# Node scales from two stacked passes of 512 rows, transposed on VectorE, and the bias as one stacked pass

### What does this kernel compute?

```python
# x: (8192, 128), adj: (8192, 8192), W1: (128, 16), W2: (16, 128, 128), b: (16, 128), all float32
node = x @ W1                                   # 16 scales for each node
hw = jnp.einsum('nc,kcf->nkf', x, W2)
mix = jnp.einsum('nk,nkf->nf', node, hw)
y = jax.nn.relu(adj @ mix + node @ b)
s = x + y
out = (s - mean(s)) / sqrt(var(s) + 1e-5)       # over the last axis
```

### Which lines change?

The node product is turned round. W1 arrives tiled eight times along its columns, as four groups of 32 rows of the result, in each the rounded W1 (16) and its rest (16); it is the stationary operand of two passes over 512 nodes, with the rounded x and its rest, into one PSUM bank. The rows of the result are then the scales by W1's two parts, repeated in all four groups. VectorE transposes 32x32 blocks, one instruction for each group of rows, and adds the two parts to give node with nodes on the partitions. A ScalarE copy and a VectorE subtraction on the upper half of the partitions split the same bank into nT; one pass of nT against b, stacked likewise, adds the bias at any visit of a block, and bias_unit picks a unit for each block. The second load of x, the product W1 @ b and W1T go. The scales of a half are made two steps later than before.

```diff
-        x_last = sb("x_last", [P, XR, ROWS])
+        fin = sb("fin", [P, 2, ROWS])
+        y_sb = sb("y_sb", [P, 2, QT, F])
...
-        w1_sb = sb("w1_sb", [P, K])
-        w1T_sb = sb("w1T_sb", [K, P])
-        b_sb = sb("b_sb", [K, F])
-        wb = sb("wb", [P, F])
+        w1_sb = sb("w1_sb", [P, P // SQ, 2, K])
+        w1_hl = sb("w1_hl", [P, P // SQ, 2, K], F32R)
+        b_sb = sb("b_sb", [P, F])
+        b_hl = sb("b_hl", [P, F], F32R)
+        nT = sb("nT", [P, NR, ROWS], F32R)
+        parts = sb("parts", [P, HT, 2, K])
...
-        node_ps = [bank[7][:, HT * K * h:HT * K * (h + 1)] for h in range(2)]
-        wb_ps = bank[7][:, 2 * P:3 * P]
...
+        def bias_unit(h):
+            u = h
+            while u < 8 * h - LEAD + 4:
+                u += NB
+            return u
+        bias_at = {bias_unit(h): h for h in range(HALVES)}
+        bias_order = sorted(bias_at)
+        def bias_count(h):
+            return bias_order.index(bias_unit(h)) + 1
...
+            sp.dma_start(w1_sb[:], W1.rearrange("c (i s k) -> c i s k", s=2, k=K)).then_inc(w1_in, 16)
             load_x(0)
-            sp.dma_start(w1_sb[:], W1).then_inc(w1_in, 16)
...
-            def copy_node(h):
+            def hi_of_node(h):
                 act.wait_ge(node_done, h + 1)
-                if h >= 2:
-                    act.wait_ge(scaled_done, KA * HT * (h - 1))
-                    act.wait_ge(added, KV * HT * (h - 1))
-                nc.scalar.copy(node[:, h % 2].rearrange("p t k -> p (t k)"), node_ps[h % 2]).then_inc(node_copied, 1)
+                if h >= NR:
+                    act.wait_ge(b_used, bias_count(h - NR))
+                nc.scalar.copy(nT[:, h % NR], node_ps[:]).then_inc(nT_hi_done, 1)
             def scale_bank(tile, q):
                 h = tile // HT
                 if tile % HT == 0 and q == 0:
-                    act.wait_ge(node_copied, h + 1)
+                    act.wait_ge(node_ready, h + 1)
...
-                if j % 8 == 6 and 1 <= (j + 2) // 8 < HALVES:
-                    copy_node((j + 2) // 8)
+                if j % 8 == 7 and 1 <= (j + 1) // 8 < HALVES:
+                    hi_of_node((j + 1) // 8)
...
+            def node_scales(h):
+                dve.wait_ge(node_done, h + 1)
+                dve.wait_ge(nT_hi_done, h + 1)
+                if h >= 1:
+                    dve.wait_ge(node_ready, h)
+                if h >= 2:
+                    dve.wait_ge(scaled_done, KA * HT * (h - 1))
+                    dve.wait_ge(added, KV * HT * (h - 1))
+                turned_node = node_ps[:].rearrange("p (t i n) -> p i t n", t=HT, i=P // SQ)
+                for i in range(P // SQ):
+                    rows = slice(SQ * i, SQ * (i + 1))
+                    nc.vector.transpose(parts[rows].rearrange("p t s k -> p t (s k)"), turned_node[rows, i]
+                                        ).then_inc(node_turned, 1)
+                dve.wait_ge(node_turned, P // SQ * (h + 1))
+                nc.vector.tensor_tensor(node[:, h % 2], parts[:, :, 0], parts[:, :, 1], ALU.add
+                                        ).then_inc(node_ready, 1)
+                nc.vector.tensor_tensor(nT[P // 2:, h % NR], node_ps[P // 2:], nT[P // 2:, h % NR], ALU.subtract
+                                        ).then_inc(nT_lo_done, 1)
...
+            node_scales(0)
+            dve.wait_ge(b_hi_done, 1)
+            for i in (1, 3):
+                rows = slice(SQ * i, SQ * (i + 1))
+                nc.vector.tensor_tensor(b_hl[rows], b_sb[rows], b_hl[rows], ALU.subtract).then_inc(b_lo_done, 1)
             for j in range(LEAD - 2):
                 mix_step(j)
                 mix_end(j)
+                if j % 8 == 7:
+                    node_scales((j + 1) // 8)
...
             def make_node(h):
-                pe.wait_ge(x_in[h % 2], 16 * (h // 2 + 1))
+                pe.wait_ge(xT_hi_done, h + 1)
+                pe.wait_ge(xT_lo_done, h + 1)
                 if h >= 1:
-                    pe.wait_ge(node_copied, h)
-                for t in range(HT):
-                    ins = nc.tensor.matmul(node_ps[h % 2][:, K * t:K * (t + 1)], xT[:, h % 2, P * t:P * (t + 1)],
-                                           w1_sb[:], start=True, stop=True)
-                ins.then_inc(node_done, 1)
+                    pe.wait_ge(nT_hi_done, h)
+                    pe.wait_ge(nT_lo_done, h)
+                    pe.wait_ge(node_turned, P // SQ * h)
+                w1 = w1_hl[:].rearrange("p i s k -> p (i s k)")
+                nc.tensor.matmul(node_ps[:], w1, xT_lo[:, h % 2], start=True, stop=False)
+                nc.tensor.matmul(node_ps[:], w1, xT_hi[:, h % 2], start=False, stop=True).then_inc(node_done, 1)
...
-                if j % 8 == 4 and 1 <= (j + 4) // 8 < HALVES:
-                    make_node((j + 4) // 8)
+                if j % 8 == 6 and 1 <= (j + 2) // 8 < HALVES:
+                    make_node((j + 2) // 8)
...
-            def bias_term(e):
-                if e == 0:
-                    pe.wait_ge(wb_copied, 1)
-                pe.wait_ge(xl_in[e % XR], 16 * (e // XR + 1))
-                nc.tensor.matmul(acc[(LAST + e) % ACCS][:], wb[:], x_last[:, e % XR], start=False, stop=False
-                                 ).then_inc(b_used, 1)
+            def bias_term(u):
+                h = bias_at[u]
+                if u == bias_order[0]:
+                    pe.wait_ge(b_hi_done, 1)
+                    pe.wait_ge(b_lo_done, 2)
+                pe.wait_ge(nT_hi_done, h + 1)
+                pe.wait_ge(nT_lo_done, h + 1)
+                nc.tensor.matmul(acc[u % ACCS][:], b_hl[:], nT[:, h % NR], start=False, stop=False).then_inc(b_used, 1)
...
-                if u == LAST - 3:
-                    pe.wait_ge(node_copied, HALVES)
-                    pe.wait_ge(w1T_in, 16)
-                    pe.wait_ge(b_in, 16)
-                    nc.tensor.matmul(wb_ps, w1T_sb[:], b_sb[:], start=True, stop=True).then_inc(wb_done, 1)
                 pair(u, 1)
-                if c == CH - 1:
-                    bias_term(blk)
-                    if blk >= 2:
-                        turn(blk - 2)
+                if u in bias_at:
+                    bias_term(u)
+                if c == CH - 1 and blk >= 2:
+                    turn(blk - 2)
...
-        "W1": L0_gnn_W1,
-        "W1T": L0_gnn_W1.T,
+        "W1": np.tile(L0_gnn_W1, (1, P // K)),
         "W2": L0_gnn_W2.transpose(1, 0, 2).reshape(D, K * F),
-        "b": L0_gnn_b,
+        "b": np.tile(L0_gnn_b, (P // K, 1)),
```

More of the change, by code:

```diff
@@ L21, with graph_norm_kernel @@
 XR = 4
+NR = 3
+SQ = 32
 LEAD = 22
 EPS = 1e-05
-def graph_norm_kernel(nc, xT_d, xrow_d, adj_d, W1, W1T, W2, b, out):
+def graph_norm_kernel(nc, xT_d, xrow_d, adj_d, W1, W2, b, out):
     CH, NB = adj_d.shape[0], adj_d.shape[1]
-    K = W1.shape[1]
-    F = W2.shape[1] // K
+    F = b.shape[1]
+    K = W2.shape[1] // F
     KB = 512 // F
@@ L42, in graph_norm_kernel @@
     LAST = UNITS - NB
-    assert F == P and KB == 4 and KA == 8 and KV == 8
+    assert F == P and KB == 4 and KA == 8 and KV == 8 and 2 * K == SQ
     with ExitStack() as ctx:
@@ L78, in graph_norm_kernel @@
         eps_sb = sb("eps_sb", [P, 1])
-        fin = sb("fin", [P, 2, ROWS])
-        y_sb = sb("y_sb", [P, 2, QT, F])
         o_sb = sb("o_sb", [P, 2, QT, F])
@@ L90, in graph_norm_kernel @@
         prod = bank[2:6]
-        node_ps = [bank[7][:, HT * K * h:HT * K * (h + 1)] for h in range(2)]
-        wb_ps = bank[7][:, 2 * P:3 * P]
+        node_ps = bank[7]
         turned = [bank[2], bank[3]]
@@ L96, in graph_norm_kernel @@
         w1_in = sem("w1_in")
-        w1T_in = sem("w1T_in")
         b_in = sem("b_in")
@@ L101, in graph_norm_kernel @@
         ident_set = sem("ident_set")
+        w1_hi_done = sem("w1_hi_done")
+        w1_lo_done = sem("w1_lo_done")
+        b_hi_done = sem("b_hi_done")
+        b_lo_done = sem("b_lo_done")
         w2_hi_done = sem("w2_hi_done")
@@ L106, in graph_norm_kernel @@
         node_done = sem("node_done")
-        node_copied = sem("node_copied")
+        nT_hi_done = sem("nT_hi_done")
+        nT_lo_done = sem("nT_lo_done")
+        node_turned = sem("node_turned")
+        node_ready = sem("node_ready")
         prod_done = sem("prod_done")
@@ L119, in graph_norm_kernel @@
         drained = sem("drained")
-        wb_done = sem("wb_done")
-        wb_copied = sem("wb_copied")
         b_used = sem("b_used")
         xb_in = [sem(f"xb_in{s}") for s in range(XR)]
-        xl_in = [sem(f"xl_in{s}") for s in range(XR)]
         o_turned = sem("o_turned")
@@ L167, in load_adj @@
                 sp.dma_start(a_ring[:, i % AR], adj_d[c, blk, i % 2]).then_inc(a_in[i % AR], 16)
[L169 to L175, removed]
             def load_rows(e):
@@ L190, in _ @@
             load_x(1)
-            sp.dma_start(w1T_sb[:], W1T).then_inc(w1T_in, 16)
             sp.dma_start(b_sb[:], b).then_inc(b_in, 16)
@@ L202, in _ @@
                     e = u - LAST
```

(20 more changed lines are left out.)

### What did one profiled run look like?

How to read it: one execution, slowest core, us unless ns; L and a number is a source line. 1 busy time by engine, 2 the same in 40 slices (tenths; PEclk the granted TensorE clock), 3 DMA queues, 4 the chain that set the end, 5 groups by cost and what they waited for, 6 DMA issues and landing times.

```text
span 951.6 us, 12731 instructions
## 1 busy us (share of the span) xinstructions
PE 916.0 (96%) x4066; PEld 748.0 (79%) x4066; DVE 909.0 (96%) x1396; ACT 708.5 (74%) x1159; POOL 257.7 (27%) x167
## 2 busy tenths in 40 slices
PE   6999999999999999999999999999999999999991
PEld 5778888888888888888888888888888888777660
DVE  4799999999999999999999999999999999989994
ACT  6787777777777777777777777777777777677764
POOL 4754435232322322232132223213222222000000
PEclk9999999999999999999999999999999999999995
DMA  8079898888888887988888888888878889999941
GB/s 343 23 281 325 297 323 311 325 300 320 312 307 306 316 309 293 318 315 306 303 310 312 297 320 314 306 304 306 310 293 320 309 311 336 414 412 352 376 163 66
DMA packets 46930, 287.11 MB, mean 302 GB/s; under 512 B 5360, under 2 KB 5392, under 8 KB 14096
## 3 DMA queue, kind: packets, MB, share of 16 engines
q1 hardware_dynamic: 44560, 282.11, 80.9%
q10 hardware_dynamic: 2304, 4.20, 1.2%
HBM read 282.09 MB, written 4.19 MB: 301 GB/s over the span
## 4 chain that ended last, share of the span: by engine, by line
PE 87%; DVE 4%; issue 3%; ACT 2%; POOL 2%; DMA 1%; SPq 0%; DVEq 0%; ACTq 0%; POOLq 0%
PE bank L590 23%; PE bank L591 23%; PE bank L595 23%; PE bank L561 5%; PE bank L562 5%; PE bank L563 5%; ACT o_sb L338 2%; DVE lo_ring L393 2%; POOL scaled L232 1%; PE bank L537 1%; DVE stats L472 1%; PE bank L605 1%; POOL folded_sum L237 1%; DMA scaled<-W 1%; ACT scaled L290 0%
## 5 line engine op out<-in xcount | busy, mean ns | idle before, releaser
L322 ACT CAST hi_ring<-a_ring 128x1024 fp32r<-128x1024 f32 x512 | 535.8, 1058 | 193.8 <-PE bank L595 193.7
L393 DVE TENSOR_TENSOR lo_ring<-a_ring,hi_ring 128x1024 fp32r<-128x1024 f32 x512 | 639.0, 1283 | 1.6 <-ACT hi_ring L322 1.5
L590 PE MATMUL bank<-hi_ring,mix_lo 128*128 128x512 f32 x1024 | 402.4, 393 | 0.2 <-POOL mix_lo L244 0.2
L591 PE MATMUL bank<-hi_ring,mix_hi 128*128 128x512 f32 x1024 | 398.9, 390 | 0.0
L595 PE MATMUL bank<-lo_ring,mix_hi 128*128 128x512 f32 x1024 | 316.3, 390 | 4.7 <-DVE lo_ring L393 4.6
L232 POOL TENSOR_TENSOR scaled<-scaled 128x512 f32<-128x512 f32 x64 | 105.2, 1644 | 523.5 <-ACT scaled L290 310.3
L595 PEld LDWEIGHTS bank<-lo_ring,mix_hi 128*128 128x128 f32 x1024 | 191.5, 188 | 48.1 <-DVE lo_ring L393 8.2
L590 PEld LDWEIGHTS bank<-hi_ring,mix_lo 128*128 128x128 f32 x1024 | 192.3, 188 | 40.5 <-POOL mix_lo L244 0.7
L591 PEld LDWEIGHTS bank<-hi_ring,mix_hi 128*128 128x128 f32 x1024 | 192.3, 188 | 39.6 <-issue 0.5
L290 ACT ACTIVATE scaled<-bank,node 128x128 f32<-128x128 f32 x512 | 145.3, 368 | 8.9 <-PE bank L563 7.5
L412 DVE SCALAR_TENSOR_TENSOR part<-bank,node,part 128x128 f32<-128x128 f32 x384 | 108.7, 335 | 0.6 <-PE bank L563 0.6
(11 more groups left out here) (33 smaller groups left out, 218.4 us busy)
## 6 DMA issues: line engine op xcount, KB each, us to landing
a_ring<-adj SPq DMA_DIRECT2D x256, 1024.0 KB, 4.8
xT<-x_cols SPq DMA_DIRECT2D x16, 256.0 KB, 5.0
x_last<-x_cols SPq DMA_DIRECT2D x16, 256.0 KB, 9.0
x_blk<-x_rows SPq DMA_DIRECT2D x16, 256.0 KB, 7.4
out<-o_sb ACTq DMA_DIRECT2D x16, 256.0 KB, 3.9
scaled<-W SPq DMA_DIRECT2D x4, 256.0 KB, 4.6
w_sb<-W SPq DMA_DIRECT2D x1, 8.0 KB, 2.4
w1T_sb<-W1T SPq DMA_DIRECT2D x1, 8.0 KB, 5.3
```

The costliest lines, as they stand in the source:

```text
L322: nc.scalar.copy(hi_ring[:, g % RING], a_ring[:, i % AR, 2 * (pr % 2):2 * (pr % 2) + 2]).then_inc(hi_done, 1)
L393: nc.vector.tensor_tensor(lo_ring[:, g % RING], a_ring[:, i % AR, 2 * (pr % 2):2 * (pr % 2) + 2], hi_ring[:, g % RING], ALU.subtract).then ...
L590: nc.tensor.matmul(sums, mix_lo[:, c % 2, t], hi_ring[:, s, n], start=(t == 0), stop=False)
L591: nc.tensor.matmul(sums, mix_hi[:, c % 2, t], hi_ring[:, s, n], start=False, stop=False)
```

### How fast was the old version?

| | |
|---|---|
| time of the profiled execution | 953.59 us |
| its span | 951.6 us |
| PE busy | 916.0 us (96%) |
| DVE busy | 909.0 us (96%) |
| ACT busy | 708.5 us (74%) |
| POOL busy | 257.7 us (27%) |
| granted TensorE clock | 0.99 |
| HBM read | 282.09 MB |
| PE, DVE busy from 840 to 860 us | 20.00 of 20; 16.37 of 20 |
| PE, DVE busy from 880 to 900 us | 18.16 of 20; 17.87 of 20 |
| lines of the chain | L590, L591, L595 23% each; L561, L562, L563 5% each; L605 1%; L537 1% |

### Faster or slower?

Change in run time: +3.0%.

| | before | after |
|---|---|---|
| median of the timed runs | 954.03 us | 982.94 us |
| ratio after / before | | 1.0305 (95% interval 1.0292 to 1.0318) |
| span of the profiled execution | 951.6 us | 980.4 us |

What follows compares the result with a forecast made beforehand. TensorE was taken to set the pace, only just ahead of VectorE. TensorE's 9 us less, about 3 us given back by VectorE and 2 to 3 us at the start made net 4 us less: 950.5 us, from 944 to 960.

Steps and rivals of the forecast that it cites:

- TensorE sets the pace in the middle, only just: Away from the two ends: TensorE sets the pace, with TensorE and VectorE both busy throughout from 200 to 400 us.
- TensorE's saving is 9 us: TensorE: node passes save 5.4 us, bias leaving the last sixteen units near 7, added bias passes cost 3.7; sum 9 less.
- VectorE's added work is 1.9 us: VectorE, each half: four transposes at 0.26 us, the sum of the parts and a 0.6 us subtraction, near 1.9 us.
- VectorE had 1.7 us of room in eight units: VectorE does two units in 13.17 us, ScalarE needs 13.60; 1.7 us left in eight units, part taken by GpSimd's bursts.
- only 3 us are given back: VectorE goes from a little room to none and gives back about 3 us of TensorE's gain.
- 13.60 us of the ring: Time ScalarE, tied to TensorE by the ring, needs for two units, 103.77 to 117.37 us.
- the scales come later at the start, 2 to 3 us: Ahead of the first unit: first scales wait for a wider copy and the VectorE chain, costing another 2 to 3 us.
- The other side that was named: VectorE's 1.9 us meets no room, TensorE waits for lo_ring: 0.6 us per period, about 961 us; chance of slower 0.28.

### Why was the prediction wrong?

The prediction was 950.5 us, 4 us faster, with a range to 960 us; measured were 982.94 us, 28.9 us slower. The main cause: the change puts 2.35 us of work on VectorE in each period of eight units (the units between the scales of one half chunk and the next), in a stretch where VectorE was full already, and TensorE then waits for lo_ring. With that work alone put on the kernel before, on spare data that nobody waits for, the kernel took 992.8 us (ratio 1.0415); with the TensorE part of the change alone it took 947.6 us. Below, the middle is the stretch from the first finished unit to the last 16 units, and holds 13 of the 16 halves; a burst is three lo_ring subtractions in a row.

- **That TensorE sets the pace in the middle, only just: right, and its last two words decided.** The period of eight units was 55.36 us before, with both engines busy throughout; it is 57.19 us after.
- **That TensorE's saving is 9 us: the mechanism right, the size not reached.** With the TensorE part alone the kernel was 6.0 us faster. The last 16 units, where the float32 bias pass had stood, gave 4.1 us where near 7 were expected; no engine waits for a transfer there, so that x is no longer loaded a second time explains none of it. The middle gave 2.5 us, where the smaller node product less the bias passes moved there makes 1.7 (5.4 less 3.7), and 1.4 us went at the start.
- **That VectorE's added work is 1.9 us: too low.** Four transposes take 1.34 us where 1.04 was reckoned from the multiply-adds, the subtraction 0.7 in place of 0.6, and the whole group 2.35 us.
- **That VectorE had 1.7 us of room in eight units, part of it taken by GpSimd, so that only 3 us are given back: this is the step that failed.** There was no such room. The new instructions take VectorE 28.1 us in the middle, and the middle is 29.0 us longer than with TensorE's part alone, 26.5 us longer than before. The 1.7 us came from two units between 101 and 115 us, done in 13.17 us against 13.60 us of the ring. Those two units hold no burst in which GpSimd makes the rests of x and of the mix, and there is one in every period: three lo_ring subtractions take 5.07 us there (from 426.19 us in the kernel before) in place of 3.48 us. Four times 13.17 us and this burst's 1.6 us are 54.3 us of the 55.36. Much of the rest is that in most pairs of units a single lo_ring subtraction took 1.5 to 1.7 us beside GpSimd's fold, where those two units have 1.28.
- **What fills VectorE is its standing still beside GpSimd.** With GpSimd's two subtractions left out of the changed kernel, and all of the new VectorE work in it, the kernel took 955.0 us and TensorE was busy throughout in the middle; without any change of its instructions the lo_ring subtraction fell from 1287 to 1218 ns. In the middle VectorE's lo_ring and mix_raw took 25.9 us less, and the middle was 25.5 us shorter. The Trainium skill, page "SBUF — State Buffer", section "SBUF: two separate sides", says that VectorE with two SBUF inputs and GpSimd contend for one pair of ports as an exclusive lock, and that the loser waits for the whole instruction. The trace agrees: the sum of two 128-column tiles in SBUF (mix_raw) takes 0.28 us or, with GpSimd at work, 0.82 us, while the four multiply-adds out of PSUM stay at 1.11 us; and a fold of GpSimd that takes 1.3 us alone, begun beside a burst, took 4.22 us and ended 1.2 us behind the burst.
- **The cost is not in proportion.** With the 0.7 us subtraction alone on VectorE the kernel took 970.4 us, 22.9 us over none; with transposes and sum alone 972.6 us; with all 982.9 us. VectorE's time standing still moves too: lo_ring and mix_raw took 603.6 us of the middle with TensorE's part alone, 611.6 us with the subtraction, 602.6 us with transposes and sum, 600.8 us with all. So the subtraction alone costs 8.0 us more than its own 9.0 us of work, where the middle is 20.5 us longer than with none; the remaining 3.5 us were not traced. A second slow burst in each period, beside a fold (4.5 us in place of 3.5), is no part of that: what it loses, the single lo_ring subtraction and mix_raw win back in the same pair of units. Bursts that meet both instructions of a fold are (5.1 us); there are 23 of 4.9 us and more with the subtraction alone, 12 with none and with all. Why they fall so was read from the traces and not tried by itself.
- **That the scales come later at the start, 2 to 3 us: right in kind, too small.** The first unit was finished 6.2 us later, and 1.4 us later without VectorE's part. ScalarE waits for the scales three times before the first unit, 7.9 us in all, and the prediction had counted only the first.
- **The other side that was named, waits for lo_ring, 961 us:** the mechanism is the one that came, and the period grew by 1.8 us, not 0.6. The 0.6 does not follow from its own condition: with no room at all the whole 1.9 us is paid, which over thirteen and a half periods is an estimate of 26 us, and 26.5 us were measured in the middle.

ScalarE's wait for the scales in the middle, 4.8 us in each half, looks like the cause and is not: with the whole chain one step earlier that wait was gone and the kernel took 986.8 us, 4 us more.

### What carries over to other kernels?

Where two engines are both shown busy throughout, the room on the second can't be read from a fair stretch: sum its own distances over one whole period, bursts of the neighbour that it contends with included, before moving work to it. Of what TensorE's part saved, 3.9 us in the last units stayed, and VectorE's 2.35 us in every 55 cost 29 us in the middle. A long wait that appears beside the new work is worth one run that takes it away without taking the work away; here that gained nothing. And a rival is priced by its own condition: "no room at all" means that the whole of the added work is paid.

### What did the runs show of the hardware that was not expected?

- A lo_ring subtraction (128x1024, both operands in SBUF) and a GpSimd instruction hold each other up, either way round: beside VectorE's three in a row GpSimd's fold of 1.3 us took 4.22 us (from 527.29 us in the kernel after), and beside two instructions of GpSimd the three took 5.09 us in place of 3.48. In the profile both count as busy meanwhile: VectorE stood at 200.00 of 200 us.
- A cost out of proportion: 0.7 us of VectorE work in each period of 55 us made the kernel 22.9 us longer, a further 1.7 us only 12.5 us, as the time that VectorE stands still beside GpSimd moved with it (603.6, 611.6 and 600.8 us of lo_ring and mix_raw in the middle).
- The same four transposes, sum and subtraction cost the kernel before 39 us with SBUF operands, and the changed kernel 35 us (982.9 against 947.6 us), where transposes and subtraction read PSUM. Where they read made little difference to the instructions themselves: in the middle they took 27.5 us from SBUF and 28.1 us from PSUM.
